# Loading the queries and keys of the next head but one in parts, and starting a head's search at slot 3

## What was changed

The six transfers that filled the buffers of a head become twelve. Of q the first 3584 columns of 4096 are loaded once tile 6 has its scores, of k the first 2048 columns once the last tile has used those columns, and the rest of both, as before, once all scores of the head are computed. The first chunk of a search waits for the early parts, the first chunk that reads a column of k from 2048 on also for the late ones. The loads of the first two heads are cut in the same way. FIRST_SLOT goes from 4 to 3, so the chunks of a search are spread over one more slot.

```diff
--- before.py
+++ after.py
@@ -661,9 +661,13 @@
 NPAIR = len(PAIRS)
 NIT = 2 * NPAIR
 NCHUNK = len(CHUNKS)
+
+EARLY_Q = T - QT
+EARLY_K = T // 2
+LATE_CHUNK = min(c for c in range(NCHUNK) if CHUNKS[c][0][-1] * P >= EARLY_K)
 BANKS = 3
 MAXIMA = NB // CHUNK_BLOCKS + 1
-FIRST_SLOT = 4
+FIRST_SLOT = 3
 LAST_SLOT = NPAIR - 6
 PV_LAG = 3
 OUT_LAG = 1
@@ -771,7 +775,8 @@
             .rearrange("p (b q two) -> p b q two", b=NP_BUF, two=2)
 
         filled = sem("filled")
-        qk_loaded = [sem("qk_loaded0"), sem("qk_loaded1")]
+        early_loaded = [sem("early_loaded0"), sem("early_loaded1")]
+        late_loaded = [sem("late_loaded0"), sem("late_loaded1")]
         v_loaded = [sem("v_loaded0"), sem("v_loaded1")]
         shift_loaded = [sem("shift_loaded0"), sem("shift_loaded1")]
         scores_ready = sem("scores_ready")
@@ -817,9 +822,11 @@
             rows, j, blocks, paired = CHUNKS[c]
             bank = bank_of(base, c)
             if c == 0:
-                pe.wait_ge(qk_loaded[b], base["loads"][b])
+                pe.wait_ge(early_loaded[b], base["loads"][b])
                 if base is not first:
                     pe.wait_ge(shift_ready, base["head"])
+            if c == LATE_CHUNK:
+                pe.wait_ge(late_loaded[b], base["loads"][b])
             before = c - (2 * BANKS if base is first else BANKS)
             if before >= 0:
                 pe.wait_ge(search_used, base["chunk"] + (before + 1))
@@ -876,14 +883,15 @@
             sp.dma_start(q_sb[b][ROWS:ROWS + 1, :],
                          shift[:, :]).then_inc(shift_loaded[b], 16)
 
-        def sp_load(sp, head, b):
-            rows = bass.ds(head * D, D)
-            for at, part in ((0, 0), (1, 0), (2, 1)):
-                sp.dma_start(q_sb[b][at * D:(at + 1) * D, :], scratch["qk"][0, part, rows, :])\
-                    .then_inc(qk_loaded[b], 16)
-            for at, part in ((0, 0), (1, 1), (2, 0)):
-                sp.dma_start(k_sb[b][at * D:(at + 1) * D, :], scratch["qk"][1, part, rows, :])\
-                    .then_inc(qk_loaded[b], 16)
+        def sp_load(sp, head, b, which, cols, loaded):
+            tile = (q_sb, k_sb)[which][b]
+            for at, part in ((0, 0), (1, which), (2, 1 - which)):
+                sp.dma_start(tile[at * D:(at + 1) * D, cols],
+                             scratch["qk"][which, part, bass.ds(head * D, D), cols]).then_inc(loaded[b], 16)
+
+        def sp_load_late(sp, head, b):
+            sp_load(sp, head, b, 0, slice(EARLY_Q, T), late_loaded)
+            sp_load(sp, head, b, 1, slice(EARLY_K, T), late_loaded)
 
         def sp_load_v(sp, head, b):
             sp.dma_start(v_sb[b][:, :, :], scratch["v"].rearrange("(n p) h m -> p n h m", p=P)
@@ -1210,7 +1218,9 @@
             for b in (0, 1):
                 sp.sem_inc(out_saved[b], 16)
             for b in (0, 1):
-                sp_load(sp, b, b)
+                sp_load(sp, b, b, 0, slice(0, EARLY_Q), early_loaded)
+                sp_load(sp, b, b, 1, slice(0, EARLY_K), early_loaded)
+                sp_load_late(sp, b, b)
                 sp_load_v(sp, b, b)
             sp_shift(sp, first, 0)
 
@@ -1235,12 +1245,21 @@
                         sp.wait_ge(sums_inverted, 1)
                         sp.dma_start(scratch["inverse"][0:EARLY, :].rearrange("h (s q) -> h s q", s=SPREAD),
                                      early_sums[:, 0, :]).then_inc(inverse_saved, 16)
+                    if load and i == NT - 2:
+
+                        sp.wait_ge(scores_ready, it * (2 * NIT) + s * (2 * NPAIR) + 2 * (tile_end(NT - 2) + 1))
+                        sp_load(sp, it * 2 + (s + 2), s, 0, slice(0, EARLY_Q), early_loaded)
                     if i == NT - 1:
+                        if load:
+
+                            sp.wait_ge(scores_ready, it * (2 * NIT) + s * (2 * NPAIR)
+                                       + 2 * (tile_end(NT - 2) + 1 + EARLY_K // (2 * P)))
+                            sp_load(sp, it * 2 + (s + 2), s, 1, slice(0, EARLY_K), early_loaded)
                         sp_shift(sp, search_base(it, s), 1 - s)
                         if load:
 
                             sp.wait_ge(scores_ready, it * (2 * NIT) + (s + 1) * (2 * NPAIR))
-                            sp_load(sp, it * 2 + (s + 2), s)
+                            sp_load_late(sp, it * 2 + (s + 2), s)
                     store_output(it, s, i)
                 if load:
 
```

## The program it belongs to

```python
def _causal_attention(Q, K, V):
    D = Q.shape[-1]
    scores = jnp.einsum('bhqd,bhkd->bhqk', Q, K) / jnp.sqrt(jnp.asarray(D, Q.dtype))
    T = Q.shape[2]
    causal = jnp.tril(jnp.ones((T, T), dtype=bool))
    scores = jnp.where(causal, scores, jnp.asarray(-jnp.inf, scores.dtype))
    probs = jax.nn.softmax(scores, axis=-1)
    return jnp.einsum('bhqk,bhkd->bhqd', probs, V)
...
x = L0_attn_x
xn = _layernorm(x, axis=-1)
x = x + _L0_attn_ref(xn, L0_attn_W_attn, L0_attn_W_proj, L0_attn_w_std, L0_attn_w_rec) + _L0_ffn_ref(xn, L0_ffn_gate_w, L0_ffn_up_w, L0_ffn_down_w, L0_ffn_gate_scale, L0_ffn_up_scale, L0_ffn_down_scale)
```

## Baseline

| what | value |
|---|---|
| time, median of 3 runs | 3025.01 us (3024.67 to 3026.08) |
| the profiled execution: time / span | 3023.56 us / 3021.7 us |
| busy PE / PEld / DVE / ACT / POOL | 92% / 57% / 60% / 49% / 34% |
| mean granted TensorE clock | 0.959 |
| DMA, mean | 56 GB/s |
| chain that ended last | PE 57%, issue 5%, DMA 4% |
| loads of q_sb / k_sb | 48 each, 256 KB each, 4.0 / 6.0 us from issue to landing |

### Its profile

The page is one execution under the profiler, slowest core; times in us unless marked ns, Lnnn a source line. Parts: engine busy times, 40 slices in busy tenths (PEclk is TensorE's granted clock), DMA queues, the critical chain, the costliest instruction groups (busy, mean ns, idle before and its releaser), DMA issues.

```text
span 3021.7 us, 63370 instructions
## 1 busy us (share of the span) xinstructions
PE 2790.3 (92%) x21529; PEld 1711.5 (57%) x21552; DVE 1804.3 (60%) x2936; ACT 1485.2 (49%) x2814; POOL 1017.5 (34%) x636
## 2 busy tenths in 40 slices
PE   4899999999978999999999999999999999996885
PEld 1344444444424776776766767667667677673332
DVE  6633333333387775866866768668668686683433
ACT  4422223222204666666666666666666666664332
POOL 1000000000012544554545445445454455444342
PEclk9999999999957999999999999999999999998888
DMA  7111001110040022022021120220211202202443
GB/s 270 68 56 56 35 21 55 56 56 18 39 84 15 23 47 55 18 58 51 19 57 35 35 57 16 58 52 17 58 33 39 55 16 57 60 18 88 142 140 113
DMA packets 140228, 169.73 MB, mean 56 GB/s; under 512 B 74444, under 2 KB 90828, under 8 KB 136860
## 3 DMA queue, kind: packets, MB, share of 16 engines
q1 hardware_dynamic: 135020, 152.99, 17.9%
q10 hardware_dynamic: 4912, 12.87, 1.3%
HBM read 89.94 MB, written 75.76 MB: 55 GB/s over the span
## 4 chain that ended last, share of the span: by engine, by line
PE 57%; issue 5%; DMA 4%; DVE 3%; POOL 2%; SPq 1%; ACT 0%; POOLq 0%; ACTq 0%
PE out_ps L987 15%; PE search L829 14%; PE scores L959 13%; PE out_ps L999 10%; DVE row_max L851 2%; DMA k_sb<-qk_scratch 2%; PE search L836 2%; POOL probs_low L921 1%; PE search L1044 1%; POOL parts L935 1%; PE search L841 1%; DMA parts<-inverse_scratch 1%; PE scores L964 1%; DMA late_sums<-out_scratch 1%; PE out_ps L981 0%
## 5 line engine op out<-in xcount | busy, mean ns | idle before, releaser
L1148 ACT ACTIVATE probs<-scores 128x512 f32<-128x512 f32 (+3 forms) x2304 | 1172.8, 560 | 710.4 <-PE scores L959 519.4
L851 DVE TENSOR_REDUCE row_max<-search 128x1 f32<-128x512 f32 (+1 forms) x1983 | 1200.6, 650 | 467.4 <-PE search L829 456.7
L921 POOL TENSOR_TENSOR probs_low<-probs 128x1024 f16<-128x1024 f32 (+1 forms) x576 | 956.4, 1661 | 1035.3 <-ACT probs L1148 661.4
L959 PE MATMUL scores<-q_sb,k_sb 97*64 97x512 f16 (+3 forms) x4608 | 1030.2, 367 | 70.7 <-issue 36.3
L829 PE MATMUL search<-k_sb,q_sb 96*64 96x512 f16 (+1 forms) x3966 | 896.7, 375 | 35.0 <-DMA k_sb<-qk_scratch 31.1
L987 PE MATMUL out_ps<-probs,v_sb 128*64 128x512 f32 (+1 forms) x2304 | 672.9, 587 | 0.0
L959 PEld LDWEIGHTS scores<-q_sb,k_sb 97*64 97x64 f16 x4608 | 418.9, 110 | 312.2 <-issue 150.0
L829 PEld LDWEIGHTS search<-k_sb,q_sb 96*64 96x64 f16 x3966 | 372.6, 111 | 182.3 <-issue 68.3
L999 PE MATMUL out_ps<-probs,v_sb 128*64 128x512 bf16 (+2 forms) x2304 | 403.7, 359 | 0.0
L275 PE MATMUL tok_ps<-xt_part,gate_up 128*128 128x512 f16 x1536 | 334.1, 379 | 2.8 <-DVE fuse L518 2.8
L999 PE MATMUL out_ps<-probs_low,v_sb 128*64 128x512 f16 (+2 forms) x1152 | 276.7, 349 | 2.2 <-POOL probs_low L921 2.2
(11 more groups left out here) (132 smaller groups left out, 1806.9 us busy)
## 6 DMA issues: line engine op xcount, KB each, us to landing
out_scratch<-out_sb SPq DMA_DIRECT2D x120, 256.0 KB
qk_scratch<-qk_part SPq DMA_DIRECT2D x128, 128.0 KB, 2.0
v_scratch<-v_rows SPq DMA_DIRECT2D x32, 512.0 KB, 2.6
v_sb<-v_scratch SPq DMA_DIRECT2D x16, 1024.0 KB, 11.1
parts<-out_scratch SPq DMA_DIRECT2D x32, 512.0 KB
q_sb<-qk_scratch SPq DMA_DIRECT2D x48, 256.0 KB, 4.0
k_sb<-qk_scratch SPq DMA_DIRECT2D x48, 256.0 KB, 6.0
x_sb<-in_x SPq DMA_DIRECT2D x8, 1024.0 KB, 14.3
```

What stands on the lines that cost most here:

```text
L851: ins = nc.vector.reduce_max(row_max[:, rows[0], j // CHUNK_BLOCKS:j // CHUNK_BLOCKS + 1], bank[:, 0:blocks * P], AX.X)
L921: nc.gpsimd.tensor_tensor(probs_low[:, buf, 0:width], probs[:, n % NP_BUF, 0:width], probs_high[:, n % NP_BUF, 0:width, 1], ALU.subtract)\
L959: mm = nc.tensor.matmul(bank[h:h + 2 * D, 0:width], k_sb[s][0:ROWS + 1, j * P + h:j * P + h + 2 * D], q_sb[s][0:ROWS + 1, i * QT + q0:(i + ...
L1148: nc.scalar.activation(probs[:, n % NP_BUF, col:col + width], scores[m % BANKS][:, 0:width], ACT.Exp, scale=EXP_SCALE).then_inc(exp_done, 1)
```

## A guess before measuring

TensorE was taken as the bound between 1040 and 2740 us, so only its idle time or clock pays. Sum: 3025.0 - 16.1 - 2.5 - 3 = 3003.4 us; predicted 3003 us, 8 in 10 between 2984 and 3017.

## On the chip

Faster: a run takes 1.5% less time than it did.

| | median us | lowest to highest | ratio to before, 95% interval |
|---|---|---|---|
| before, 6 runs | 3022.03 | 3015.29 to 3026.08 | |
| changed, 6 runs | 2974.80 | 2972.40 to 2980.24 | 0.9848 [0.9838, 0.9858] |

The kernel became 47.2 us faster. The profiled execution has a span of 2975.2 us against 3021.7 us, so 46.5 us are to be found between the two traces.

The account below looks back on a forecast made before the run.

Parts of the forecast that it names:

- The waits for k_sb: Search waits between 1040 and 2740 us: 16.1 us in 8 waits go and nothing takes their place, minus 16.
- The first load: Cut from 1.5 to 1.08 MB, so the DVE-bound first search behind it simply starts earlier: minus 2.5 us.
- The loop pauses: Six "issue" pauses at the loop's turn, 36.3 us: shorten if instruction fetch competes with the load, 0.5 us each, minus 3.
- The clock: TensorE's clock, 0.66 in 1175 to 1190 us at the loop pauses: left as it is, no gain counted.
- The first slot: Moving search into slot 3 shifts work and doesn't reduce it; no gain counted.
- The way to the slower side: Early loads make shift or instruction fetch 2.5 us late in 14 heads: 21.6 us eaten, near 3038 us; slower 0.06.

## Afterwards

### Why the prediction was wrong in size, and what the runs showed

The measured time was 2974.8 us, 47.2 us faster than before. The forecast was 3003 us with a range of 2984 to 3017 us: the right way, with half the gain. (It took 21.6 us off 3025.0 us, the median of three runs; the six runs of before have 3022.0 us.)

**The main cause.** Before the change, 1.5 MB of q and k were read just where TensorE's loop turns, and this held TensorE up at the turn: six pauses of 6.0 us. By the times of the instruction packets, below, what was held up is the fetch of the loop's first instructions. With most of the load done earlier they are 2.9 us, which gives 18.7 us, and the clock falls for a shorter time after them. The proof is a run that kept the early loads but read the same six whole transfers once more at the turn, into a tile that nothing uses: the pauses went from 17.6 back to 35.7 us, and the time from 2974.8 to 2997.0 us (21 us by the ratios to the kernel before). The second cause, 16.1 us, is the one the change's loads show directly: the search no longer waits for k_sb.

**The waits for k_sb: right.** The forecast took 16.1 us off for eight waits of about 2 us, because early parts would have landed before the search begins. They went to zero. Other waits grew by 2.2 us in the same heads, 2.0 of it for ScalarE's exponentials. With parts only at the boundary inside the loop body seven of them went (14.1 us), and the kernel was 11.4 us faster.

**The first load: the wait was right, the gain was not.** It was put at 2.5 us, from 0.45 MB less at 169 GB/s, and the first search was to start that much earlier. The wait fell from 15.0 to 12.7 us, by 2.3 us. But the search ended at 927.7 us against 928.7 us, only 1.0 us earlier. It is bound by DVE, and DVE was not done with the output weights (w_proj) when TensorE got its data, at 847.8 and 845.7 us. DVE's last work on these weights and its first row maxima, before and changed:

```profile
849.28 2.35 DVE L1064 SCALAR_TENSOR_TENSOR w_proj_sb<-probs,w_factor,w_proj_sb 128x2048 f16<-128x2048 f32 x1 [2.02 <-ACT w_proj_sb L1167]
851.55 0.75 DVE L851 TENSOR_REDUCE row_max<-search 128x1 f32<-128x256 f32 x2
```

```profile
848.32 2.35 DVE L1072 SCALAR_TENSOR_TENSOR w_proj_sb<-probs,w_factor,w_proj_sb 128x2048 f16<-128x2048 f32 x1 [2.01 <-ACT w_proj_sb L1175]
850.59 0.75 DVE L858 TENSOR_REDUCE row_max<-search 128x1 f32<-128x256 f32 x2
```

The forecast knew that DVE bounds the search, and still took TensorE's start for its start.

**The loop pauses: the step that failed.** The forecast saw that the pauses coincide with the load, said that the fetch might compete with it, and then counted 0.5 us a pause, 3 us in all. Each fell by 3.1 us. The trace of before had what was needed to size it. In the first half of the first pause the load took 95.5% of the 16 DMA engines, and the 16 KB packet on the instruction queue began only 3.4 us in; TensorE went on 2.9 us later. The other kernels repeat it, by the packet records of the first pause:

| kernel | packet begins, us into the pause | pause, us |
|---|---|---|
| before | 3.40 | 6.31 |
| whole transfers read again at the turn | 3.14 | 6.06 |
| slot 3 alone, whole loads | 3.05 | 6.03 |
| parts only inside the loop body, search from slot 4 | 3.44 | 6.39 |
| early parts read again at the turn | 1.18 | 4.06 |
| changed | 0.66 | 3.14 |
| parts alone, search from slot 4 | 0.17 | 2.76 |
| late parts and V after the turn | 0.19 | 2.76 |

TensorE goes on 2.5 to 3.0 us after the packet begins, whatever came before it; over all 48 pauses of the eight kernels it is 2.5 to 3.1 us. That this packet is TensorE's own is inferred from this, since the trace names the queue and not the engine it serves. The Trainium skill, page "Runtime: NRT & Kernel Launch", section "Instruction fetch mechanics", says that instructions are refilled by DMA in blocks of 16 KiB, at a cost that is mostly hidden, but that a taken branch to a target outside the instructions at hand makes the engine wait for a DMA fetch. The trace agrees: the packets on the instruction queue q8 have 16384 bytes, and TensorE stops wherever its loop turns. The page has no figure for this stop; here it is 2.9 us with idle queues and 6.0 us behind the load.

**The clock: left as it was, and worth some 6 us.** The forecast saw 0.66 granted in the 15 us around the first turn and let it stand. With the shorter pause it is 0.89. By the clock's records, the time between 945 and 2645 us at 1.2 GHz fell from 47.8 to 23.9 us; the heads of before run on, with one more stretch of 3.4 us at 2673 us. With this one, and leaving out what lies inside the pauses, TensorE worked some 35 us at that level before and some 23 us after, and half of the difference, 6 us, is time won (an estimate from these records).

**The sum.** The stretch from the end of the first search to the first wait behind the overlapped heads, before and changed:

```profile
928.70:2747.10 1818.40, 1755.28 (x16548) 1259.75 (x16548) 1291.65 (x2139) 1161.15 (x2294) 896.46 (x542) 0.98 0.17 40
```

```profile
927.70:2702.90 1775.20, 1744.68 (x16548) 1296.47 (x16548) 1284.36 (x2139) 1159.47 (x2294) 896.38 (x542) 0.99 0.16 41
```

It is 43.2 us shorter. With the 1.0 us ahead of it and 2.3 us behind it (1.5 of these in two waits for DVE, 44.1 and 7.9 us before, 43.9 and 6.6 us after) these are the 46.5 us between the spans. Inside it TensorE is idle 32.6 us less: 18.7 for the pauses and 16.1 for k_sb, less the 2.2 us that came up. And it is busy 10.6 us less with the same 16548 matmuls. The clock explains some 6 us of that by the estimate above; some 4 us are not accounted for.

**The first slot.** The forecast called moving search into slot 3 a shift of work worth nothing. Alone, on whole loads, it costs 29.1 us: the search asks one slot sooner for data that land when they did, so it waits 32.4 us instead of 16.1, and the clock falls after each of these eight waits too. With the parts, the kernel with slot 4 took 2981.7 us (ratio 0.9876 [0.9859, 0.9892] against 0.9848 [0.9838, 0.9858]), so slot 3 seems to give back some 0.3%. The traces show 2.9 us less waiting for the exponentials (4.9 against 2.0 us); the rest stays open, and the intervals nearly touch. The parts are what makes slot 3 usable.

**The way to the slower side did not come.** Early loads beside the last slots and the shift's transfer were feared to delay the next head. TensorE has no wait for the shift after the first head in the changed kernel.

**What stays open.** Reading only the early parts again at the turn, 1.08 MB in rows of 7168 and 4096 bytes ahead of the late parts, brought back 1.0 us a pause, not 3. The instruction packet got in while that load still ran and the DMA engines were full. Whether the length of the rows, their order or the number of transfers decides this was not tried. The Trainium skill, page "DMA: Bandwidth & Descriptors", section "Queues, rings and completion order", says that a DMA engine takes turns between its queues packet by packet; how long an instruction packet then waits depends on what is ahead of it, and no run here shows the turns of one engine.

### What to carry to other kernels

Look at what the DMA queues carry in the microseconds in which an engine's loop turns: an "issue" pause at a turn has a floor (2.9 us here), and what exceeds it can be a fetch behind a bulk load, which moving the load removes. How full the DMA engines are does not tell how long the fetch waits. Cutting a load so that most of it lands early pays twice, in the wait for the data and in what the load no longer hinders. A consumer is moved earlier only together with its data: the same one-slot move cost 29.1 us without them. And data that land earlier pay only as far as the engine that bounds the stage is ready for them: of 2.3 us at the first search 1.0 us was left.

### What the runs showed of the hardware

- A turn of TensorE's loop costs 2.6 to 3.1 us with no load beside it, and 5.8 to 6.4 us in the four kernels in which six transfers of 256 KB, in rows of 8192 bytes, are under way at its start (the DMA engines 93 to 99% busy in its first 3 us). With rows of 4096 and 1024 bytes, and the engines just as full, it costs 3.7 to 4.1 us.
- In the kernel before, TensorE kept its full clock after seven of nine idle gaps of about 2 us, and fell to 1.2 GHz for 3.4 us after two (at 2624 and 2672 us). After gaps of 4.1 us in the kernel with slot 3 alone the clock was at 1.2 GHz for 3.4 to 6.8 us, and around the turns of before, with gaps of 6 us, for 6.8 to 10.2 us. With gaps of 2.7 to 3.2 us, in the changed kernel, it fell at four of the six turns, and in the same kernel with the search from slot 4 it fell at each turn or within 9 us behind it.
- The first search runs wholly at 1.2 GHz (0.50 granted from 850 to 934 us, in both kernels), but there DVE is the bound (80.85 of 84 us), so the low clock can cost little.
